# Second modulation in the middle of an attention segment, and seven matmuls in the slot at a segment's change

**Profiler page.** The page is one execution under the profiler, slowest core; times in us unless marked ns, Lnnn a source line. Parts: engine busy times, 40 slices in busy tenths (PEclk is TensorE's granted clock), DMA queues, the critical chain, the costliest instruction groups (busy, mean ns, idle before and its releaser), DMA issues.

```text
span 2463.9 us, 44292 instructions; the slowest of 8 cores (2436.9 to 2463.9 us)
## 1 busy us (share of the span) xinstructions
PE 2345.8 (95%) x17764; PEld 1327.1 (54%) x17764; DVE 583.3 (24%) x1114; ACT 1417.2 (58%) x1521; POOL 451.7 (18%) x423
## 2 busy tenths in 40 slices
PE   2899999999999899999999998899999999999999
PEld 1444666666666566666666665444444444444444
DVE  2632111111111211111236667411102020101101
ACT  1732999999889799999877776612130302112130
POOL 1320011111111111111045556411001010101000
PEclk9887899999999999999999999999999999999999
DMA  9704011031231312113255456661111020111101
GB/s 185 251 5 66 5 27 27 6 53 36 48 53 31 52 31 44 35 31 63 51 150 163 141 165 185 200 211 54 43 43 54 33 86 18 69 35 52 52 18 43
DMA packets 108023, 179.58 MB, mean 73 GB/s; under 512 B 37984, under 2 KB 70828, under 8 KB 106288
## 3 DMA queue, kind: packets, MB, share of 16 engines
q1 hardware_dynamic: 88976, 140.57, 18.6%
q0 software_dynamic: 18704, 35.65, 9.4%
q10 hardware_dynamic: 144, 0.52, 0.1%
HBM read 162.04 MB, written 67.12 MB: 93 GB/s over the span
## 4 chain that ended last, share of the span: by engine, by line
PE 89%; DVE 3%; issue 3%; DMA 2%; ACT 2%; POOL 0%; DVEq 0%; SPq 0%; ACTq 0%; POOLq 0%
PE bk L195 45%; PE sc L195 43%; DMA wm<-wmod 2%; PE bk L199 1%; DVE ao_ch L206 1%; DVE rec L624 1%; ACT h2T L202 1%; ACT hT L202 1%; PE sc L199 0%; DVE bst L787 0%; DMA xr<-x 0%; DMA xo<-x 0%; DVE Wo_sb L214 0%; DVE bst L301 0%; DVE bst L303 0%
## 5 line engine op out<-in xcount | busy, mean ns | idle before, releaser
L202 ACT ACTIVATE expT<-sc,Bneg 128x1024 bf16<-128x1024 f32 x1024 | 1111.0, 1116 | 181.5 <-PE sc L195 175.4
L195 PEld LDWEIGHTS bk<-v_aug,expT 128*128 128x128 bf16 x8192 | 547.7, 98 | 240.5 <-issue 37.6
L195 PE MATMUL bk<-v_aug,expT 128*128 128x129 bf16 x8192 | 645.4, 222 | 14.5 <-DVE rec L624 8.4
L195 PE MATMUL sc<-qS,kS 128*128 128x512 bf16 x2048 | 615.2, 382 | 1.2 <-DVE v_aug L206 0.4
L202 ACT ACTIVATE g<-sc,vecT 128x512 bf16<-128x512 f32 x256 | 175.5, 688 | 646.6 <-PE sc L195 646.6
L195 PE MATMUL sc<-h2F,w1q 128*128 128x512 bf16 x2048 | 443.8, 379 | 3.5 <-ACT g L202 3.5
L195 PEld LDWEIGHTS sc<-h2F,w1q 128*128 128x128 bf16 x2048 | 200.2, 98 | 245.1 <-issue 4.4
L195 PE MATMUL bk<-hT,Wre 128*128 128x512 bf16 x768 | 266.3, 383 | 3.8 <-DVE tg L218 2.8
L206 POOL TENSOR_TENSOR x1f<-x1f,gbb 128x1024 f32<-128x1024 f32 x32 | 75.5, 2363 | 715.3 <-DMA x1f<-x_scr 715.3
L195 PE MATMUL bk<-w2hi,g 128*128 128x512 bf16 x768 | 173.6, 379 | 0.0
L195 PE MATMUL bk<-w2lo,g 128*128 128x512 bf16 x768 | 173.6, 379 | 0.0
(11 more groups left out here) (140 smaller groups left out, 1481.4 us busy)
## 6 DMA issues: line engine op xcount, KB each, us to landing
xr<-x SPq DMA_DIRECT2D x32, 512.0 KB, 7.0
w_scr<-w POOLq DMA_DIRECT2D x32, 512.0 KB, 5.4
xo<-x SPq DMA_DIRECT2D x32, 512.0 KB, 5.5
x_scr<-xo SPq DMA_DIRECT2D x32, 512.0 KB, 4.2
x1f<-x_scr SPq DMA_DIRECT2D x32, 512.0 KB, 4.1
out<-x1f SPq DMA_DIRECT2D x32, 512.0 KB, 2.9
wms<-wmod POOLq DMA_DIRECT2D x8, 1024.0 KB, 9.1
ao_scr<-ao_ch SPq DMA_DIRECT2D x32, 256.0 KB, 2.7
```

Source lines behind the costliest of these rows:

```text
L195: return p.op("tensor", lambda e: e.matmul(out, lhsT, rhs, start=start, stop=stop, skip_group_check=True), waits, sig)
L202: return p.op("scalar", lambda e: e.activation(out, in_, fn, bias=bias, scale=scale), waits, sig)
```

**Starting point.**

| what | value |
|---|---|
| time, median of 3 runs | 2446.02 us (lowest 2445.36 us) |
| the profiled execution: its own time | 2465.43 us |
| the profiled execution: span of its slowest core | 2463.9 us (cores: 2436.9 to 2463.9 us) |
| TensorE matmuls busy | 2345.8 us, 95% of the span |
| ScalarE busy | 1417.2 us, 58% |
| VectorE busy | 583.3 us, 24% |
| chain that ended last, TensorE's share | 89% |
| exponentials on ScalarE | 1024 of 1116 ns |
| products with V on TensorE, idle before them | 14.5 us, most ended by VectorE's reciprocals (8.4 us) |
| mean granted clock of the profiled core | 0.979 of full speed (its die's median 0.987) |

**Computes.**

```python
mod = (_silu(L0_c) @ L0_wmod).reshape(8, 6, 1, -1)
sa, ca, ga, sb, cb, gb = (mod[:, i] for i in range(6))
ga = (2 * (ga >= 0) - 1) * jnp.maximum(jnp.abs(ga), 0.25)      # gb likewise
h = _layernorm(x) * (1 + ca) + sa
# attention: q, k, v = h @ Wq + bq, ...; 8 heads of 128; attn = softmax(q k^T / sqrt(128))
# out = attn @ v1 - lam * (attn @ v2); layernorm over all heads, * 0.2, @ Wo + bo
x = x + ga * attention(h)
h = _layernorm(x) * (1 + cb) + sb
x = x + gb * (gelu(h @ w1 + b1) @ w2 + b2)                     # w1: 1024 x 4096
```

**Modification.** In `segment_fill` the first projection of a segment puts seven matmuls and not six into the slot at the segment's change, and one and not two into the slot after it. The call of `mod2` stands after the first query projection, and not after the second, in the eight segments that have one.

```diff
@@ segment_fill
         c = 2 * qc
-        yield from group(H2, 0, c, (6, 2))
+        yield from group(H2, 0, c, (7, 1))
         yield from idle(gap)
         if qc > 0:
             yield from norm_slot(H2, c - 1)
...
         yield from idle(gap)
         if bound:
             yield from bound_slots(h + 1)
+        if j is not None:
+            yield from mod2(j)
         yield from group(H2, 0, c + 1, g8)
         yield from idle(gap)
         yield from norm_slot(H2, c)
         yield from group(H2, 1, c + 1, g8)
-        if j is not None:
-            yield from mod2(j)
```

**Predicted.** TensorE was taken to set the pace in heads 0 to 5, its waits adding directly to the time. Removing 7.6 + 3.9 us and adding 4.4 us saves 7.1 us of 2446 us: 2439 us, range 2431 to 2448 us.

**Effect.** Faster: a run takes 0.71% less time than it did.

| | before | after |
|---|---|---|
| median | 2446.02 us (3 runs, 2445.36 to 2447.15 us) | 2429.19 us (4 runs, 2426.8 to 2429.61 us) |
| the profiled execution: its own time | 2465.43 us | 2428.98 us |
| the profiled execution: span of its slowest core | 2463.9 us | 2427.4 us |
| spans of the eight cores | 2436.9 to 2463.9 us | 2419.9 to 2427.4 us |

The ratio of the changed kernel to the one before is 0.9929, with a 95% interval from 0.9917 to 0.9941: 17.4 us faster, 0.7%.

The account below looks back on a forecast made before the run.

Parts of the forecast that it names:

- those on the reciprocals: Heads 0 to 5: TensorE's waits on reciprocals, twice at each of four segment changes, would go, 7.6 us together.
- the sum: Over heads 0 to 5: 7.6 + 3.9 us of waits removed, 4.4 us added, 7.1 us saved.
- the query's eviction of 0.75 us: Just ahead of the reciprocals at eight segment changes: leaves about 0.55 us of idle time each, 4.4 us in all.
- the wait for bank 7: TensorE's wait at the second modulation's last four pieces: stays, about 0.66 us four times, only elsewhere.
- the short waits (0.17 us each) on ao_ch: At segment changes: the seventh matmul, 0.22 us of work, removes most other ao_ch waits; all ao_ch waits make 3.9 us.
- strongest way to the other side: Segment changes: eviction costs 0.75 us at eight and more, larger slot starves ScalarE 0.2 us at 24; about 2449 us.

Follow-up runs that it names:

- the stall put back: Three extra chained VectorE operations ahead of the reciprocals at four segment changes, added to the changed kernel; 2446.8 us, 0.9992 of the kernel before.
- three operations later: Three tg operations that read no accumulator issued one slot later, behind the reciprocals, against the kernel before; 2435.4 us, ratio 0.9976.

**Why the prediction was wrong.**

The prediction had the direction and the place, and was less than half as large as the gain: 7.1 us and 2439 us, where 17.4 us and 2429.2 us were measured, outside its range of 2431 to 2448 us.

The main cause of the outcome is that the last four modulation pieces no longer put five VectorE operations (on the tiles tg) ahead of the reciprocals that free the accumulator banks at a segment's end. That stall cost twice: TensorE waited 7.7 us for reciprocals at four changes, and right after the stalls its clock fell to 1.2 GHz three times on most cores, for 3.4 us each, about 4.1 us of time. The move alone gave 11.9 of the 17.0 us saved in heads 0 to 5. Leaving the matmuls where they were and issuing three of the five operations after the reciprocals gave 12.3 us. Putting three VectorE operations ahead of the reciprocals of the changed kernel brought 10.8 us of waits and three clock falls back, 15.9 us between the ends of segments 9 and 16. The 5.1 us by which the whole change gained more than the move alone are the seventh matmul's.

- The prediction said that TensorE's waits are all that can be won and took 7.6 us for those on the reciprocals. These waits were right: they went from 7.7 us to nothing. The step that failed is that the clock had no term in the sum. The trace before already showed it: the slowest core's timeline has, right after the stall at 856 us, eight products with V that take 1.07 us and not 0.62 us. The term left out is about 4.1 us (two cores of one execution, one with a fall and one without, differ by 1.2 to 1.6 us).
- It said that the query's eviction of 0.75 us, which the move puts ahead of the reciprocals, would leave about 0.55 us of idle time at eight changes, 4.4 us. This was the second step that failed. The listed wait at such a change is 0.16 us, 1.3 us at all eight, and the time lost at the four changes that had no tg stall before is 0.9 us with six matmuls in the slot and 0.6 us with seven, about 0.2 us at each. The term was too large by about 3 us.
- It said that the wait for bank 7 after the tg copy moves and does not go. It stayed at 2.8 us in four places.
- It said that the seventh matmul hides the short waits (0.17 us each) on ao_ch, the product that frees the last accumulator bank, at the other changes. It did: with that edit alone these waits fell from 4.3 to 1.7 us. But it sized the term by the listed waits, 3.9 us. In heads 0 to 5 the matmul is worth 5.1 us on top of the move, its own length of 0.22 us at each of 23 changes, also where the listed wait was 0.15 us. The idle time that the profile lists is thus a little short of what TensorE really waited; why was not settled.
- The terms measured in their own runs or cores are 7.7 us of waits on reciprocals, 4.1 us of clock and 5.1 us for the seventh matmul, 16.9 of the 17.0 us. That they close so well is in part luck: the eviction costs 0.9 us in the move alone, which is not in this sum, and the stalls cost about as much more than the waits listed for them (from the first to the second of them without a fall between, the 43.8 us of core 4 became 41.7 us with the move alone, 2.1 us for 1.9 us of listed waits).
- Its strongest way to the other side was that the eviction and the larger slot eat the gain. It did not occur: the eviction cost about 0.2 us a change, and ScalarE's idle time before exponentials fell on core 0 from 171.7 to 156.2 us.

The Trainium skill, in "TensorE: Matmul & The Clock Gate", section "Why this matters for your kernels", advises against long idle gaps of TensorE between bursts of matmuls, because the clock then goes back to half speed. The traces agree that idle time of TensorE comes before the fall to half speed, and taking the idle time away took the falls away. But in the kernel before no single gap right ahead of these falls was longer than 1.50 us. What stood there was a cluster of four waits of about 0.7, 1.50, 0.42 and 0.28 us with short bursts between them, and a reader who looks for one long gap would miss it.

**What to carry to other kernels.**

Before an engine that works through its queue in order frees an accumulator that TensorE waits for, look at what else is queued ahead of it; side work of a few microseconds belongs where nobody waits, or behind the freeing operations, and the second can be had by recording three operations one slot later. When a stall on TensorE is removed, look also at how long the same matmuls take right behind it: if they ran at half clock, the gain is the wait and the clock. Take the clock's price from two cores or two changes that differ in the fall alone, not from the work that the slow stretch could not do. Where work is moved to fill a wait, count only the wait that is really there, and look for evictions that will overlap rather than add.

**What the runs showed of the hardware.**

- The clock fell after clusters of short waits with bursts of matmuls between them. In the kernel before, 2.86 to 2.93 us of waits at each of four changes, the longest 1.50 us, were followed by a fall at three of them on six cores and at two on the other two, which came to the same changes some 25 us later with the same waits. With 2.64 to 2.70 us (seven matmuls) one or two falls followed, with 2.9 to 3.2 us (the stall put back) three. With 0.94 us (three operations later), and 0.56 us more at two of the changes 2.6 us later, none did on any of eight cores. But the sum of the waits is no rule: at the end of head 5, near 1117 us, waits of 0.33 and 1.50 us were followed by a fall on all eight cores of that same kernel, and on one of eight in the changed kernel, with the same two waits. What decides between them stays open.
- Each fall lasted 3.4 us. At half clock that is 1.7 us of work, but it cost 1.2 us at two of the places and 1.6 us at the third.
- The stretches between the ends of two segments repeat from core to core within 0.3 us in 286 us, far closer than whole executions do (2436.9 to 2444.7 us on six undisturbed cores). Where the time of a whole execution was too disturbed to tell 10 us apart, these rows told 1 us.
- VectorE and GpSimd can slow each other: with the stall put back, the second of three VectorE operations of 128x512 took 1.34 us and not 0.69 us, at the same time as GpSimd's square of a 128x512 tile, which took 1.55 us and not 1.04 us. It was so at all four changes and on all eight cores. Each was slowed while the other was at work: on core 0 VectorE's first operation began at 623.61 us, the square at 623.65 us and VectorE's second operation, the slow one, at 624.40 us.
